# A fused attention and mixture-of-experts layer: the router's gate held still in four column groups, the experts' weights spread over partitions by transfers, and VectorE taking up low parts

## The chip, the cores and the metric

The kernel runs as one program on the 8 cores of one Trainium2 chip, each core with its own 512 of the 4,096 tokens; no core waits for another. The metric is the device time of the slowest core in microseconds. Before the change it is 161.11 us, the median of 3 runs (160.94 to 161.53).

## The reference

The input is 2 sequences of 2,048 tokens with 512 features in float32. Only the second half matters for the change:

```python
x = x + layernorm(attention(layernorm(x)))      # 16 heads of 32, 4 of keys, window 128
y = layernorm(x)
logits = y @ gate_w.T                            # 8 experts
probs = softmax(logits); rw, sel = top_k(probs, 2); rw = rw / rw.sum()
combine = zeros(T, 8).at[token, sel].add(rw)     # two weights per token
down = einsum('td,ebd->teb', y, wd) + bd         # 128 features per expert
h = gelu(down) * combine[:, :, None]
expert_out = einsum('teb,edb->td', h, wu) + combine @ bu
shared = gelu(y @ ws_d.T + bs_d) @ ws_u.T + bs_u
x = x + layernorm(expert_out + shared)
```

Every expert is computed for every token, and the combine weights, zero for all but two experts, switch the others off.

## The kernel before, in words

Each core works on 4 tiles of 128 tokens. There is no scheduler: each engine's program is written out by hand, the engines meet at semaphores, and each engine executes in its written order. TensorE (`pe`) multiplies and transposes, ScalarE (`act`) and VectorE (`dve`) empty PSUM, GpSimd (`pool`) does element work in SBUF, and SyncE (`sp`) issues nearly all transfers.

**Split products.** Large products are done in the type fp32r. Each operand is split in a high part (its value rounded to fp32r, a copy by ScalarE: `down_high`, `up_high`, `h_high`, `x2_high`) and a low part (value minus high part, a subtraction: `down_low`, `up_low`, `h_low`, `x2_low`). Each product is then three matmuls: high by high, high by low, low by high.

**Attention** fills the first 88 us or so: 16 chunks (`SLOTS`) of scores, exponentials, transposes and values. The normalised residual of tile t is turned by `x2_transposes(t)`, so that x2T_hi and x2T_lo hold features on partitions and tokens in the free dimension.

**The feed-forward part** has 9 units (`UNITS`): unit 0 is the shared expert, units 1 to 8 the experts. `down(e, cols)` is 12 matmuls (4 chunks of features by three parts) into one PSUM bank. For units 0 to 5 it is cut in two halves of 256 tokens: `first_tiles` is done while tiles 2 and 3 are still being normalised, `last_tiles` afterwards. ScalarE's `gelu(e)` empties the bank, VectorE's `h_weighted(e)` multiplies by the expert's weight, `h_high(e)` and `h_low(e)` split the result, and `up(e, j)` adds it into one of four output banks, one for each tile j. `wait_up(e)` holds TensorE until the unit's h_low and wu_lo are there. wu_hi, wu_lo, h_hi and h_lo have three buffers (`BUFS`), so that `up_high(e)` waits until `up` of unit e-3 is done. The last three units (6, 7, 8) are summed tile by tile, so that tile 0 is finished while TensorE still works on the others.

**The router.** `logits(j)` holds a tile of x2T still and moves the gate's two parts (16 columns) through it, 8 matmuls a tile, into `c_bank`. VectorE (`router_logits`, `router_ranks`, `router_weights`) finds the two best experts and their weights. `combine_turn` turns these (`comb_rows`) into combT, with experts on partitions. An expert's weight for each token is then needed on all 128 partitions; `spread(e)` gets it with one matmul: a constant matrix `pick`, which selects the expert's rows, by combT, 512 columns. Its result stays in PSUM, and `h_weighted(e)` reads it from there.

After the last unit each tile has a tail: statistics on VectorE, a power on GpSimd (`rsqrt_out`), a shift on ScalarE, the residual sum on VectorE, and a transfer out.

Of the kernel before, what the change touches and what calls it, by code (L numbers as in the profile page):

```python
# [7 lines left out]
ALU = mybir.AluOpType  # L8
# [4 lines left out]
P = 128  # L13
# [4 lines left out]
KC = E // P  # L18
# [109 lines left out]
def build(nc, ins, out):  # L128
# [8 lines left out]
    with keep:  # L137
# [5 lines left out]
        gate_raw = sb(keep, "gate_raw", [P, KC, EXPERTS])  # L143
        gate = sb(keep, "gate_parts", [P, KC, 2 * EXPERTS], F32R)
# [45 lines left out]
        h_hi, h_lo = sf("h_hi", [BOT, BUFS, OWN], F32R), sf("h_lo", [BOT, BUFS, OWN], F32R)  # L190
        lg, ex, rank, comb = (sf(n, [P, TILES, EXPERTS]) for n in ("lg", "ex", "rank", "comb"))
# [7 lines left out]
        pick = sf("pick_sb", [P, EXPERTS, P], F32R)  # L199
# [119 lines left out]
        def _(sp):  # L319
# [20 lines left out]
            sp.dma_start(gate_raw[:, :, :], ins["gate"]).then_inc(ld_gate, 16)  # L340
# [15 lines left out]
            sp.dma_start(b_raw[:, :], ins["b_up"]).then_inc(ld_up, 16)  # L356
# [12 lines left out]
        def _(pe):  # L369
# [180 lines left out]
            def logits(j):  # L550
# [6 lines left out]
                if j == TILES - 1:  # L557
                    last.then_inc(logits_full, 1)
# [878 lines left out]
```

## Time and profile before

| | |
|---|---|
| median of 3 runs | 161.11 us |
| profiled execution, its own time | 160.06 us |
| its span on the slowest core (core 0) | 158.3 us |
| spans of the 8 cores | 156.4 to 158.3 us |
| mean granted TensorE clock, core 0 | 0.984 |
| busy: TensorE, VectorE, ScalarE, GpSimd | 91%, 66%, 56%, 42% |

The span runs from the first to the last instruction of a core, and 1.8 us of the profiled execution's time lie around it. Times in the profile's rows are microseconds from the start of the span. PE is TensorE's matmuls, PEld its weight loads, DVE VectorE, ACT ScalarE, POOL GpSimd, SPq SyncE's queue. A matmul's duration in a row includes the time in which it drains while the next one runs; what a matmul costs in a stream is the distance between starts. A row with xN holds N instructions from its start on. A row on a stretch (A:B) has the stretch's length, then busy time and instructions of PE, PEld, DVE, ACT and POOL, TensorE's granted clock as a share of 2.4 GHz, the transfers' share and GB/s.

### The profile page before, as it was taken

Reading aid. Unit: us, or ns where it says so; the run is one execution under the profiler, and the core shown is the slowest. Engines: PE = TensorE matmul, PEld = TensorE weight load, DVE = VectorE, ACT = ScalarE, POOL = GpSimd, SP = SyncE. Lnnn points to the kernel's source line nnn. Section 1 sums busy time; section 2 is a strip of 40 time slices with the busy share of each in tenths; the row PEclk is TensorE's granted clock in tenths of the full one; section 3 lists DMA queues with packets and bytes.
Section 4 is the critical chain, followed back from the end, with each engine's and each line's share of the span. In section 5 each row is a group of like instructions: output and inputs, shape, how many; then the busy total and the mean of one; then the engine's idle time right before and its main releaser. Section 6 shows DMA issues by size and latency. Waiting matters only on the chain.

```text
span 158.3 us, 3194 instructions; the slowest of 8 cores (156.4 to 158.3 us)
## 1 busy us (share of the span) xinstructions
PE 144.6 (91%) x1146; PEld 116.8 (74%) x1146; DVE 104.7 (66%) x335; ACT 89.2 (56%) x237; POOL 66.4 (42%) x75
## 2 busy tenths in 40 slices
PE   6997978988999999998879899999999999999960
PEld 5765867855897758875558589899998888887840
DVE  2776699796548887669883675746855413358593
ACT  3246647989864776949993542023875245555141
POOL 0355598553294754501376141130482130551152
PEclk9999999999999999999987999999999999999997
DMA  4899991000000000599920000240000000000033
GB/s 149 130 251 197 279 330 56 0 2 4 4 0 0 0 4 4 130 414 289 298 71 0 0 0 4 66 133 6 0 0 0 0 0 0 0 4 0 0 129 136
DMA packets 4895, 12.24 MB, mean 77 GB/s; under 512 B 1024, under 2 KB 2048, under 8 KB 4496
## 3 DMA queue, kind: packets, MB, share of 16 engines
q1 hardware_dynamic: 4736, 11.51, 25.2%
q0 software_dynamic: 144, 0.52, 1.1%
q8 instruction: 9, 0.15, 0.4%
q14 instruction: 6, 0.05, 0.1%
HBM read 10.99 MB, written 1.05 MB: 76 GB/s over the span
## 4 chain that ended last, share of the span: by engine, by line
PE 65%; DVE 7%; POOL 7%; DMA 5%; ACT 5%; SPq 4%; issue 3%; POOLq 1%; DVEq 0%; ACTq 0%
PE t_bank L596 10%; PE s_bank L572 9%; DMA w_raw<-w_q 5%; PE s_bank L440 5%; PE y_bank L478 5%; PE t_bank L572 5%; PE t_bank L449 4%; PE t_bank L453 3%; PE y_bank L488 3%; ACT probs L717 3%; PE y_bank L596 3%; PE y_bank L491 3%; PE y_bank L494 2%; PE s_bank L554 2%; PE t_bank L391 2%
## 5 line engine op out<-in xcount | busy, mean ns | idle before, releaser
L717 ACT ACTIVATE probs<-s_bank,neg_max 128x208 f32<-128x208 f32 x64 | 27.4, 440 | 12.8 <-DVE neg_max L1101 9.1
L1101 DVE CUSTOM_DVE_ANT_0 s_bank<-s_bank,mask_sb 128x208 f32<-128x208 f32 x64 | 22.0, 407 | 4.3 <-PE s_bank L440 4.3
L990 POOL TENSOR_TENSOR wu_lo<-wu_raw,wu_hi 128x512 fp32r<-128x512 f32 x8 | 10.3, 1294 | 25.8 <-ACT wu_hi L668 17.2
L440 PE MATMUL s_bank<-kT,qT 32*64 32x208 f32 x256 | 12.9, 359 | 4.0 <-ACT probs L717 2.6
L717 ACT ACTIVATION_READ_ACCUMULATOR probs<-s_bank,neg_max 128x1 f32 x64 | 13.5, 211 | 0.0
L440 PEld LDWEIGHTS s_bank<-kT,qT 32*64 32x64 f32 x256 | 5.1, 129 | 9.2 <-ACT probs L717 3.8
L572 PE MATMUL s_bank<-x2T_hi,wd_hi 128*128 128x256 f32 (+1 forms) x36 | 11.7, 326 | 0.0
L1301 DVE TENSOR_TENSOR h_sb<-g_sb,s_bank 128x512 f32<-128x512 f32 x8 | 5.4, 684 | 9.4 <-PE s_bank L589 9.4
L572 PE MATMUL s_bank<-x2T_lo,wd_hi 128*128 128x256 f32 (+1 forms) x36 | 11.5, 319 | 0.0
L572 PE MATMUL s_bank<-x2T_hi,wd_lo 128*128 128x256 f32 (+1 forms) x36 | 11.5, 318 | 0.0
L1092 DVE COPY pT_rest<-t_bank 80x512 f32<-80x512 f32 x16 | 10.7, 670 | 0.9 <-PE t_bank L453 0.9
L596 PE MATMUL t_bank<-wu_hi,h_hi 128*128 128x512 f32 x27 | 10.6, 393 | 0.0
L596 PE MATMUL t_bank<-wu_hi,h_lo 128*128 128x512 f32 x27 | 10.6, 392 | 0.0
L596 PE MATMUL t_bank<-wu_lo,h_hi 128*128 128x512 f32 x27 | 10.6, 392 | 0.0
L449 PE MATMUL t_bank<-ident_sb,probs 128*128 128x128 f32 x64 | 10.5, 287 | 0.0
L449 PEld LDWEIGHTS t_bank<-ident_sb,probs 128*128 128x128 f32 x64 | 6.8, 141 | 4.9 <-issue 4.1
L453 PE MATMUL t_bank<-ident_sb,probs 128*80 128x128 f32 x64 | 10.1, 282 | 0.0
L668 ACT ACTIVATE pT_main<-t_bank 128x512 f32<-128x512 f32 x16 | 9.6, 601 | 0.2 <-PE t_bank L449 0.2
L507 PE MATMUL s_bank<-warm 128*128 128x512 f32 x22 | 8.4, 533 | 1.5 <-DVE warm L1216 1.5
L901 POOL TENSOR_TENSOR w_lo<-w_raw,w_hi 128x512 fp32r<-128x512 f32 x6 | 7.6, 1279 | 4.2 <-ACT w_hi L668 4.2
L1101 DVE DVE_READ_ACCUMULATOR2_ANT neg_max<- 128x1 f32 x64 | 9.1, 142 | 0.0
L843 ACT ACTIVATE g_sb<-s_bank,b_down_sb 128x512 f32<-128x512 f32 x6 | 4.0, 688 | 8.6 <-PE s_bank L572 8.6
(202 smaller groups left out, 404.8 us busy)
## 6 DMA issues: line engine op xcount, KB each, us to landing
wd_raw<-wd SPq DMA_DIRECT2D x1, 2304.0 KB, 10.1
wu_raw<-wu SPq DMA_DIRECT2D x1, 2304.0 KB, 16.7
w_raw<-w_q SPq DMA_DIRECT2D x4, 256.0 KB, 8.1
wo_raw_sb<-wo SPq DMA_DIRECT2D x1, 1024.0 KB, 11.0
x_all<-x_rows SPq DMA_DIRECT2D x3, 256.0 KB, 3.6
out_rows<-x_all SPq DMA_DIRECT2D x3, 256.0 KB, 2.1
cs_sb<-cs SPq DMA_DIRECT2D x2, 272.0 KB, 8.9
w_raw<-w_kv SPq DMA_DIRECT2D x2, 256.0 KB, 7.1
```

The source lines that it names most:

```text
L440: last = nc.tensor.matmul(s_bank[g][h * HALF:(h + 1) * HALF, 0:WINDOW], qT[head, r, group, at:at + HALF], kT[head, WINDOW_AT[b]:WINDOW_AT[ ...
L449: last = nc.tensor.transpose(bank[:, g * P:(g + 1) * P], probs[:, c % 2, g, 0:P], ident[:, :])
L453: last = nc.tensor.transpose(bank[0:REST, g * P:(g + 1) * P], probs[:, c % 2, g, P:WINDOW], ident[:, :])
L478: last = nc.tensor.matmul(y_rows[head, :, h * HALF:(h + 1) * HALF], v[0:keys_in, b, head], pT[0:keys_in, :, at:at + HALF], start=(s == 0), ...
L507: nc.tensor.matmul(s_bank[3][:, :], warm[:, 0:P], warm[:, :], start=True, stop=True)
L572: last = nc.tensor.matmul(down_bank(e)[:, cols], w[:, e % DOWN_BUFS, c, :], x[:, c, cols], start=(i == 0), stop=(i == 3 * KC - 1))
L596: last = nc.tensor.matmul(u_bank[j][:, :], h[:, e % BUFS, tok], w[:, e % BUFS, :], start=(e == 0 and n == 0), stop=(e == UNITS - 1 and n = ...
L668: return nc.scalar.activation(out, in_, ACT.Copy)
L717: nc.scalar.activation(probs[:, c % 2, g, :], s_bank[g][:, 0:WINDOW], ACT.Exp, bias=neg_max[:, c % 2, g:g + 1], scale=-1.0, accum_out=row_ ...
L990: nc.gpsimd.tensor_tensor(wu_lo[:, e % BUFS, :], wu_raw[:, e, :], wu_hi[:, e % BUFS, :].bitcast(F32), ALU.subtract).then_inc(wu_lo_ready, 1)
L1092: nc.vector.tensor_copy(pT_rest[0:REST, c % REP, :], psum_of(use)[0:REST, :]).then_inc(emptied["pr"], 1)
L1101: nc.vector.tensor_tensor_reduce(out=s_bank[g][:, 0:WINDOW], in0=s_bank[g][:, 0:WINDOW], in1=mask_sb[:, c // REP, :], scale=-SCALE, scalar ...
```

## The change

Four things change, all of them in or after the router, but for the gate's preparation.

1. **The gate is held still.** It stays in plain fp32 (its split and the two instructions for it go), 32 columns wide for each chunk of features, with zeros behind the 8 experts. `logits(j)` puts the four chunks in the four groups of 32 columns of TensorE's array and moves the tile's 128 tokens through all of them, first of x2T_hi, then of x2T_lo. The four chunks' sums stand on four groups of partitions of `c_bank`. ScalarE copies them (`move_logits`), four transposes (`logits_turn`) bring tokens on partitions into y_bank, and VectorE adds the four chunks in one reduction. The logits of tile 2 are moved ahead of `down(3)` and the transposes of tile 3; those of tile 3 stand ahead of `down(5)`.
2. **Spread by transfers.** The turned weights get a third, unsplit copy (rows 48 to 55 of `comb_rows`). ScalarE copies it to `comb_plain`, SyncE writes 16 KB to DRAM, waits for that, and issues eight transfers that each read one row of 2 KB onto 128 partitions (256 KB each). The eight `spread` matmuls go, with the 512 KB transfer of `pick`.
3. **Low parts.** GpSimd makes `wu_lo` for units 0 and 1 alone; VectorE makes it for units 2 to 8, behind `h_low` of the unit before.
4. **Waits.** `up(0)` also waits until the logits were read from y_bank, which it writes; combT is waited for ahead of unit 1.

```diff
-        gate_raw = sb(keep, "gate_raw", [P, KC, EXPERTS])
-        gate = sb(keep, "gate_parts", [P, KC, 2 * EXPERTS], F32R)
+        gate = sb(keep, "gate_sb", [P, KC, GROUP])
...
+        lgT = sf("lgT", [P, OWN])
...
+        comb_plain = sf("comb_plain", [CROWS, OWN])
+        comb_wide = sf("comb_wide", [P, EXPERTS, OWN])
...
+        comb_dram = nc.dram_tensor("comb_dram", (EXPERTS, OWN), F32).ap()
...
-            sp.dma_start(gate_raw[:, :, :], ins["gate"]).then_inc(ld_gate, 16)
+            sp.dma_start(gate[:, :, :], ins["gate"]).then_inc(ld_gate, 16)
...
+            sp.wait_ge(comb_out, 1)
+            sp.dma_start(comb_dram, comb_plain[PLAIN_ROWS:PLAIN_ROWS + EXPERTS, :]).then_inc(st_comb, 16)
+            sp.wait_ge(st_comb, 16)
+            for e in range(1, UNITS):
+                sp.dma_start(comb_wide[:, e - 1, :], comb_dram[e - 1].partition_broadcast(P)).then_inc(ld_comb[e - 1], 16)
...
                 wait_emptied(pe, ("x2T", j))
-                for c in range(KC):
-                    for x in (x2T_hi, x2T_lo):
-                        last = nc.tensor.matmul(c_bank[:, j * 2 * EXPERTS:(j + 1) * 2 * EXPERTS], x[:, c, j * P:(j + 1) * P], gate[:, c, :],
-                                                start=(j == 0 and c == 0 and x is x2T_hi), stop=(j == TILES - 1 and c == KC - 1 and x is x2T_lo),
-                                                skip_group_check=True)
-                if j == TILES - 1:
-                    last.then_inc(logits_full, 1)
+                tok = slice(j * P, (j + 1) * P)
+                for x in (x2T_hi, x2T_lo):
+                    for c in range(KC):
+                        last = nc.tensor.matmul(c_bank[c * GROUP:(c + 1) * GROUP, tok], gate[:, c, :], x[:, c, tok].bitcast(F32), start=(x is x2T_hi), stop=(x is x2T_lo),
+                                                tile_position=(0, c * GROUP), skip_group_check=True)
+                last.then_inc(logits_full, 1)
+
+            def logits_turn():
+                pe.wait_ge(lgT_moved, 2)
+                wait_emptied(pe, ("x2T", TILES - 1))
+                for j in range(TILES):
+                    last = nc.tensor.transpose(y_bank[:, j * P:(j + 1) * P], lgT[:, j * P:(j + 1) * P], ident[:, :])
+                last.then_inc(lg_turned, 1)
 
             def down(e, cols=slice(0, OWN)):
                 if e < POOL_DOWN:
...
-            def spread(e):
-                if e in LAST_SPREAD:
-                    pe.wait_ge(g_ready, LAST_SPREAD[e] + 1)
-                elif e > 1:
-                    pe.wait_ge(h_ready, e - 1)
-                nc.tensor.matmul(spread_bank(e)[:, :], pick[:, e - 1, :], combT[:, :], start=True, stop=True).then_inc(c_full, 1)
...
-                if e == UNITS - 1:
-                    pe.wait_ge(last_wu_lo, 1)
+                if e < POOL_UP:
+                    pe.wait_ge(wu_lo_first, e + 1)
                 else:
-                    pe.wait_ge(wu_lo_ready, e + 1)
+                    pe.wait_ge(wu_lo_ready, e - POOL_UP + 1)
                 pe.wait_ge(hl_ready, e + 1)
...
-            pe.wait_ge(gate_lo, 1)
+            pe.wait_ge(ld_gate, 16)
             logits(0)
             logits(1)
             x2_transposes(last - 1)
-            for e in range(1, SPLIT_DOWN):
+            for e in range(1, SPLIT_DOWN - 1):
+                if e == SPLIT_DOWN - 3:
+                    logits(last - 1)
                 if e == SPLIT_DOWN - 2:
                     x2_transposes(last)
                 down(e, first_tiles)
             assert len(used) == len(TURNS)
-            logits(last - 1)
+            pe.wait_ge(lgT_moved, 1)
             logits(last)
+            down(SPLIT_DOWN - 1, first_tiles)
+            logits_turn()
             for e in range(SPLIT_DOWN):
                 if e == SPLIT_DOWN - 1:
                     combine_turn()
                 down(e, last_tiles)
...
-            pe.wait_ge(combT_ready, 1)
-            pe.wait_ge(ld_pick, 16)
-            spread(1)
             for e in range(UNITS - BUFS):
                 if e + SPLIT_DOWN < UNITS:
                     down(e + SPLIT_DOWN)
-                if 0 < e < UNITS - 3:
-                    spread(e + 1)
-                if e == UNITS - 4:
-                    for later in LAST_SPREAD:
-                        spread(later)
                 if e == 0:
                     pe.wait_ge(g_ready, DOWN_BUFS)
+                    pe.wait_ge(lg_ready, 1)
                 if e == 1:
+                    pe.wait_ge(combT_ready, 1)
                     pe.wait_ge(b_up_ready, 1)
                 wait_up(e)
                 for j in range(TILES):
...
+            def move_logits(tiles):
+                cols = slice(tiles.start * P, tiles.stop * P)
+                act.wait_ge(logits_full, tiles.stop)
+                copy(lgT[:, cols], c_bank[:, cols]).then_inc(lgT_moved, 1)
...
-                if c == 7:
-                    act.wait_ge(ld_gate, 16)
-                    copy(gate[:, :, 0:EXPERTS], gate_raw[:, :, :]).then_inc(gate_hi, 1)
...
             up_high(0)
+            move_logits(slice(0, last))
             x2_high(last)
             up_high(1)
+            move_logits(slice(last, TILES))
 
...
+            copy(comb_plain[LOW_ROWS:CROWS, :], c_bank[LOW_ROWS:CROWS, :]).then_inc(comb_out, 1)
             copy(combT[0:CROWS, :], c_bank[0:CROWS, :]).then_inc(combT_ready, 1)
...
-            pool.dma_start(pick[:, :, :], ins["pick"]).then_inc(ld_pick, 16)
...
-            for e in range(1, UNITS - 1):
+            for e in range(1, POOL_UP):
...
-                dve.wait_ge(logits_full, 1)
-                parts = c_bank[:, 0:TILES * 2 * EXPERTS].rearrange("p (j s e) -> p s j e", s=2, e=EXPERTS)
-                steps.mark(nc.vector.tensor_copy(lg[:, :, :], parts[:, 0]))
-                steps.wait()
-                nc.vector.tensor_tensor(lg[:, :, :], parts[:, 1], lg[:, :, :], ALU.add).then_inc(lg_ready, 1)
+                dve.wait_ge(lg_turned, 1)
+                parts = y_bank[:, :].rearrange("p (j c e) -> p j e c", j=TILES, e=GROUP)[:, :, 0:EXPERTS, :]
+                nc.vector.tensor_reduce(lg[:, :, :], parts, AX.X, ALU.add).then_inc(lg_ready, 1)
...
+                steps.mark(nc.vector.tensor_copy(comb_rows[:, :, PLAIN_ROWS:PLAIN_ROWS + n], comb[:, :, :]))
...
-                if c == 8:
-                    dve.wait_ge(gate_hi, 1)
-                    nc.vector.tensor_tensor(gate[:, :, EXPERTS:2 * EXPERTS], gate_raw[:, :, :], gate[:, :, 0:EXPERTS].bitcast(F32), ALU.subtract).then_inc(gate_lo, 1)
...
-                dve.wait_ge(c_full, e)
-                nc.vector.tensor_tensor(h_sb[:, e % BUFS, :], g_sb[:, e % DOWN_BUFS, :], spread_bank(e)[:, :], ALU.mult).then_inc(h_ready, 1)
+                dve.wait_ge(ld_comb[e - 1], 16)
+                nc.vector.tensor_tensor(h_sb[:, e % BUFS, :], g_sb[:, e % DOWN_BUFS, :], comb_wide[:, e - 1, :], ALU.mult).then_inc(h_ready, 1)
...
                 h_weighted(e)
                 h_low(e)
+                up_low(e + 1)
 
             h_weighted(UNITS - 3)
             h_weighted(UNITS - 2)
+            up_low(UNITS - 2)
             h_low(UNITS - 3)
```

TensorE's order as built, around the logits of tile 3: before, they stood behind both first halves of units 4 and 5 (t_bank), as the second group of 16 of these matmuls (the rows are followed by 12 more of the same):

```order
L572 MATMUL t_bank<-x2T_hi,wd_hi 128x256
L572 MATMUL t_bank<-x2T_hi,wd_lo 128x256
L572 MATMUL t_bank<-x2T_lo,wd_hi 128x256
L554 MATMUL s_bank<-gate_parts,x2T_hi 128x16
L554 MATMUL s_bank<-gate_parts,x2T_lo 128x16
L554 MATMUL s_bank<-gate_parts,x2T_hi 128x16
L554 MATMUL s_bank<-gate_parts,x2T_lo 128x16
```

In the changed kernel, the same place, between `down(4)` and `down(5)`:

```order
L587 MATMUL t_bank<-x2T_lo,wd_hi 128x256
L564 MATMUL s_bank<-x2T_hi,gate_sb 32x128 x4
L564 MATMUL s_bank<-x2T_lo,gate_sb 32x128 x4
L587 MATMUL t_bank<-x2T_hi,wd_hi 128x256
L587 MATMUL t_bank<-x2T_hi,wd_lo 128x256
L587 MATMUL t_bank<-x2T_lo,wd_hi 128x256
```

The 16 matmuls of 16 columns that logits of tiles 2 and 3 took together have become eight of 128 columns in four column groups for tile 3 alone, one `down` earlier. Behind `down(5)` the transposes of the logits have come in, ahead of the last halves (s_bank):

```order
L587 MATMUL t_bank<-x2T_lo,wd_hi 128x256
L587 MATMUL t_bank<-x2T_hi,wd_hi 128x256
L587 MATMUL t_bank<-x2T_hi,wd_lo 128x256
L587 MATMUL t_bank<-x2T_lo,wd_hi 128x256
L572 MATMUL y_bank<-ident_sb,lgT 128x128 x4
L587 MATMUL s_bank<-x2T_hi,wd_hi 128x256
L587 MATMUL s_bank<-x2T_hi,wd_lo 128x256
```

So the first half of unit 5 now stands between the logits and their transposes. VectorE's order over the last four units, before (h_sb is `h_weighted`, h_lo `h_low`, wu_lo `up_low`):

```order
L1301 TENSOR_TENSOR h_sb<-g_sb,s_bank 128x512
L1306 TENSOR_TENSOR h_lo<-h_sb,h_hi 128x512
L1301 TENSOR_TENSOR h_sb<-g_sb,s_bank 128x512 x2
L1306 TENSOR_TENSOR h_lo<-h_sb,h_hi 128x512 x2
L1301 TENSOR_TENSOR h_sb<-g_sb,s_bank 128x512
L1158 TENSOR_TENSOR wu_lo<-wu_raw,wu_hi 128x512
L1306 TENSOR_TENSOR h_lo<-h_sb,h_hi 128x512
L1326 BN_STATS st_o<-t_bank 128x6
```

and after:

```order
L1307 TENSOR_TENSOR h_sb<-g_sb,comb_wide 128x512
L1312 TENSOR_TENSOR h_lo<-h_sb,h_hi 128x512
L1168 TENSOR_TENSOR wu_lo<-wu_raw,wu_hi 128x512
L1307 TENSOR_TENSOR h_sb<-g_sb,comb_wide 128x512 x2
L1168 TENSOR_TENSOR wu_lo<-wu_raw,wu_hi 128x512
L1312 TENSOR_TENSOR h_lo<-h_sb,h_hi 128x512 x2
L1307 TENSOR_TENSOR h_sb<-g_sb,comb_wide 128x512
L1168 TENSOR_TENSOR wu_lo<-wu_raw,wu_hi 128x512
L1312 TENSOR_TENSOR h_lo<-h_sb,h_hi 128x512
```

The low part of the next unit's wu has come in behind each h_lo, and that of unit 7 stands between the two products of units 6 and 7 and their low parts.

## Rows read from the trace of the kernel before

**Rows 1.** The page, busy time of each engine, its share of the span and its instructions.

```profile
PE 144.6 (91%) x1146; PEld 116.8 (74%) x1146; DVE 104.7 (66%) x335; ACT 89.2 (56%) x237; POOL 66.4 (42%) x75
```

**Rows 2.** Busy time by stretch: both logits visits; the units from up(0) on.

```profile
95.59:97.29 1.70, 1.70 (x17) 1.70 (x15) 1.43 (x3) 0.00 (x0) 0.00 (x0) 1.00 0.04 10
...
106.02:107.72 1.70, 1.70 (x18) 1.70 (x17) 0.00 (x0) 0.00 (x0) 0.00 (x0) 1.00 0.28 101
...
119.84:148.13 28.29, 28.29 (x124) 23.00 (x123) 12.58 (x17) 13.19 (x22) 7.76 (x6) 1.00 0.00 1
```

**Rows 3.** Timeline of VectorE: the last tile's statistics.

```profile
152.91 0.70 DVE L1326 BATCH_NORM_STATS2 st_o<-y_bank 128x6 f32<-128x512 f32 x1
```

**Rows 4.** Timeline of TensorE: start, duration, line; transposes of tiles 2 and 3.

```profile
97.29 0.66 PE L501 MATMUL t_bank<-ident_sb,xn 128*128 128x128 f32 x4
97.70 0.36 PE L572 MATMUL s_bank<-x2T_hi,wd_hi 128*128 128x256 f32 x1
...
101.97 0.28 PE L572 MATMUL t_bank<-x2T_lo,wd_hi 128*128 128x256 f32 x1
102.44 0.66 PE L501 MATMUL y_bank<-ident_sb,xn 128*128 128x128 f32 x4 [0.19 <-DVE xn L1029]
103.04 0.39 PE L572 MATMUL t_bank<-x2T_hi,wd_hi 128*128 128x256 f32 x1
```

**Rows 5.** Timeline of TensorE: values of tile 3, in four column groups, and their neighbours.

```profile
88.48 0.63 PE L460 MATMUL t_bank<-ident_sb,inv_rows 128*128 128x128 f32 x4 [0.63 <-DVE x2T_lo L1149]
89.04 0.64 PE L478 MATMUL y_bank<-pT_main,v_main 128*32 128x256 f32 x8
...
90.37 0.62 PE L478 MATMUL y_bank<-pT_rest,v_rest 80*32 80x256 f32 x8
90.91 0.39 PE L572 MATMUL s_bank<-x2T_hi,wd_hi 128*128 128x256 f32 x1
91.13 0.28 PE L572 MATMUL s_bank<-x2T_hi,wd_lo 128*128 128x256 f32 x1
```

**Rows 6.** Timeline of TensorE: scores of a chunk, in 32-row and 64-column groups.

```profile
61.26 0.61 PE L440 MATMUL s_bank<-kT,qT 32*64 32x208 f32 x16
61.80 0.66 PE L449 MATMUL t_bank<-ident_sb,probs 128*128 128x128 f32 x4
```

**Rows 7.** Timeline of TensorE: unit 1's first matmul; the last spreads, up(5), unit 6.

```profile
125.53 0.39 PE L594 MATMUL t_bank<-b_up_parts,combT 128*128 128x512 f32 x1
...
140.94 0.86 PE L589 MATMUL s_bank<-combT,pick_sb 128*128 128x512 f32 x3
141.63 0.40 PE L596 MATMUL t_bank<-wu_hi,h_hi 128*128 128x512 f32 x1
...
144.45 0.47 PE L596 MATMUL t_bank<-wu_hi,h_hi 128*128 128x512 f32 x1
```

**Rows 8.** Timeline of ScalarE: the copy of combT, and wu_hi of unit 7.

```profile
115.63 0.59 ACT L668 ACTIVATE combT<-s_bank 64x512 fp32r<-64x512 f32 x1 [1.19 <-PE s_bank L581]
...
141.14 0.63 ACT L668 ACTIVATE wu_hi<-wu_raw 128x512 fp32r<-128x512 f32 x1 [0.82 <-PE y_bank L596]
```

**Rows 9.** Timeline of VectorE: unit 2's product and low part; the last units.

```profile
125.80 0.69 DVE L1301 TENSOR_TENSOR h_sb<-g_sb,s_bank 128x512 f32<-128x512 f32 x1 [2.11 <-PE s_bank L589]
127.19 0.69 DVE L1306 TENSOR_TENSOR h_lo<-h_sb,h_hi 128x512 fp32r<-128x512 f32 x1 [0.70 <-ACT h_hi L668]
...
142.83 1.47 DVE L1306 TENSOR_TENSOR h_lo<-h_sb,h_hi 128x512 fp32r<-128x512 f32 x2
```

**Rows 10.** Issues of transfers: count, KB of one, median us from issue to landing.

```profile
wd_raw<-wd SPq DMA_DIRECT2D x1, 2304.0 KB, 10.1
wu_raw<-wu SPq DMA_DIRECT2D x1, 2304.0 KB, 16.7
...
out_rows<-x_all SPq DMA_DIRECT2D x3, 256.0 KB, 2.1
...
b_raw<-b_up SPq DMA_DIRECT2D x1, 256.0 KB, 2.7
```

More of the change, by code:

```diff
@@ L30 @@
 POOL_DOWN = 4
+POOL_UP = 2
 DOWN_SLOTS = {13: [0], 14: [1], 15: [2, 3]}
 CROWS = 64
-LOW_ROWS = 32
+GROUP = 32
+LOW_ROWS, PLAIN_ROWS = 32, 48
 E_HALVES = [slice(0, E // 2), slice(E // 2, E)]
@@ L198, in build @@
         ve_o, rs_o, shift_o = (sf(n, [P, TILES]) for n in ("ve_o", "rs_o", "shift_o"))
-        pick = sf("pick_sb", [P, EXPERTS, P], F32R)
+        comb_plain = sf("comb_plain", [CROWS, OWN])
+        comb_wide = sf("comb_wide", [P, EXPERTS, OWN])
         b_raw = sf("b_raw", [P, E])
@@ L226, in build @@
         ld_cs0, ld_cs1, ld_mask = [sem(f"ld_cs0_{n}") for n in range(2)], sem("ld_cs1"), [sem(f"ld_mask{n}") for n in range(2)]
-        ld_wd, ld_wu, ld_up, ld_pick, st_out = (sem(n) for n in ("ld_wd", "ld_wu", "ld_up", "ld_pick", "st_out"))
+        ld_wd, ld_wu, ld_up, st_comb, st_out = (sem(n) for n in ("ld_wd", "ld_wu", "ld_up", "st_comb", "st_out"))
+        ld_comb = [sem(f"ld_comb{e}") for e in range(1, UNITS)]
+        comb_out = sem("comb_out")
+        comb_dram = nc.dram_tensor("comb_dram", (EXPERTS, OWN), F32).ap()
         w_hi_ready, w_lo_ready = sem("w_hi_ready"), [sem(f"w_lo_ready{m}") for m in range(PARTS)]
-        wo_hi_ready, wo_lo_ready, pool_set, gate_hi, gate_lo = (sem(n) for n in ("wo_hi_ready", "wo_lo_ready", "pool_set", "gate_hi", "gate_lo"))
+        wo_hi_ready, wo_lo_ready, pool_set = (sem(n) for n in ("wo_hi_ready", "wo_lo_ready", "pool_set"))
         t_full, s_full, y_full = sem("t_full"), sem("s_full"), sem("y_full")
@@ L989, in up_low @@
                 pool.wait_ge(wu_hi_ready, e + 1)
-                nc.gpsimd.tensor_tensor(wu_lo[:, e % BUFS, :], wu_raw[:, e, :], wu_hi[:, e % BUFS, :].bitcast(F32), ALU.subtract).then_inc(wu_lo_ready, 1)
+                nc.gpsimd.tensor_tensor(wu_lo[:, e % BUFS, :], wu_raw[:, e, :], wu_hi[:, e % BUFS, :].bitcast(F32), ALU.subtract).then_inc(wu_lo_first, 1)
             pool.wait_ge(comb_ready, 1)
@@ L1353, in shape_constants @@
     f = np.float32
-    pick = np.zeros((P, EXPERTS, P), f)
-    for e in range(EXPERTS):
-        pick[[e, EXPERTS + e], e] = 1
     lower = np.broadcast_to(np.tril(np.ones((EXPERTS, EXPERTS), f), -1), (P, EXPERTS, EXPERTS)).copy()
-    return dict(ident=np.eye(P, dtype=f), pick=pick, lower=lower)
+    return dict(ident=np.eye(P, dtype=f), lower=lower)
 def core_constants(first):
@@ L1407, in shared_arrays @@
     arrays["wu"] = np.concatenate([ffn["ws_u"][None], ffn["wu"]]).transpose(2, 0, 1)
-    arrays["gate"] = ffn["gate_w"].reshape(EXPERTS, KC, P).transpose(2, 1, 0)
+    arrays["gate"] = np.zeros((P, KC, GROUP), ffn["gate_w"].dtype)
+    arrays["gate"][:, :, 0:EXPERTS] = ffn["gate_w"].reshape(EXPERTS, KC, P).transpose(2, 1, 0)
     arrays["b_down"] = np.concatenate([ffn["bs_d"][None], ffn["bd"]]).T
```

12 lines of the change are left out of this document (4 added, 8 removed).

## The prediction

> **What bounds the kernel now.** I read the page first: TensorE is busy 91% of the span, the next engine 66% [rows 1]. Then the stretches: from 119.84 to 148.13 us, and in both visits to the logits, TensorE never idles at a granted clock of 1.00, that is 2.4 GHz [rows 2]. The chain of waits and TensorE's timeline agree: from the start of the feed-forward part there is one real wait, for tile 3's normalised rows. down(3) starts its last matmul, of 256 columns, at 101.97. In the last stretch 124 matmuls of 512 columns take 28.29 us, 0.228 each [rows 2]; half of that is 0.12 at most, so down(3) is through at 102.09; the transposes start at 102.44 [rows 4]. That is 0.35 us, and the array starts cold behind it: four transposes take 0.60 to the next matmul there and 0.41 where nothing was waited for (97.29 to 97.70) [rows 4]. VectorE takes up the last tile's statistics at 152.91, as TensorE ends [rows 3]; everything behind that is a tail that the change doesn't touch. So what leaves TensorE's stream after 95.59 shortens the span, as long as nobody else becomes late.
>
> **Part 1, the logits: 0.85 us less.** Before: two visits of 1.70 [rows 2], the second followed by a start of down that is 0.08 slower than steady (estimate; 90.91 to 91.13 against 0.12 in [rows 5] shows 0.10 of the same), and the wait and cold start of 0.35 + 0.19. Sum 4.02.
>
> After, the nearest row is the values of attention: also fp32, 128 deep, 32 columns held, four column groups, 256 columns moved. A set of four column groups, recorded as eight matmuls, repeats every (90.37 - 89.04) / 3 = 0.44 us [rows 5]. Half as many columns give 0.22, and a tile has two sets (hi, lo): 0.44 a tile, 1.75 for four. This takes the streaming to be the limit. The bound from below is the same 0.44, since nothing in the rows streams fp32 faster; the bound from above is that the eight recorded matmuls need 0.44 however short they are, thus 0.88 a tile. I take the low end: the scores push 16 recorded matmuls through in 0.54 us [rows 6], 34 ns each, so a set of eight at 27 ns is close to a rate that is shown, and those 0.54 include filling and draining.
>
> Entering and leaving the column groups costs too. Entering: the four transposes ahead of the values take 0.56 (88.48 to 89.04) instead of 0.44, 0.12 more. Leaving: the last set should end at 90.81, down starts at 90.91, and its second matmul comes 0.22 later instead of 0.12: 0.20 [rows 5]. The Trainium skill (TensorEngine Tiling (Array Packing), Key Properties) says that changing the tiling mode drains the array; it gives the direction, and without it the sum would gain 0.89 more; the rows show that it is paid. Three visits: tiles 0 and 1 together 0.12 + 0.10 (transposes follow), tiles 2 and 3 at 0.32 each: 0.86. The four new transposes cost 0.44 and 0.10 to restart down. Sum 1.75 + 0.86 + 0.54 = 3.15. That leaves 0.87; I use 0.85.
>
> Does the wait of 0.35 really go? x2_transposes(2) starts 0.6 earlier, since the first visit takes 0.12 + 0.88 + 0.10 = 1.10 instead of 1.70; VectorE's chain from x2_low(2) to tile 3's rows moves with it, to about 101.8. TensorE gets there at 97.29 - 0.6 + 0.41 + 1.53 + 1.44 + 0.76 (logits of tile 2) + 1.44 = 102.27. So the rows are there first, and the logits of tile 2 fill the hole. Tile 3's x2_low then ends near 104.1 and down(4) near 104.2: just hidden, and if it were 0.1 late it costs 0.1. logits_turn waits for ScalarE's copy, but down(5), 1.5 us, covers it. The two gate instructions in attention stand in no chain of waits: 0, at most 0.1 gained.
>
> **The router** gets its logits at about 107.1 instead of 108, has one reduction for two instructions and one copy more, and is done 0.8 earlier. combine_turn comes 0.84 earlier too, so TensorE, which waits nowhere there now, doesn't then.
>
> **Part 2, spread: 1.84 us less.** Three spreads take 141.63 - 140.94 = 0.69, 0.23 each [rows 7]; eight go. TensorE is solid around all of them.
>
> The price is latency. After combine_turn, ScalarE copies comb_plain first: by combT's row 115.63 + 0.59, less 0.84, ready at 115.4 [rows 8]. The write to DRAM: below 2.1 us, which 256 KB take out of SBUF; I take 2.1, so 117.5. The first 256 KB read: b_raw, the same size and direction, lands after 2.7 [rows 10]: 120.2. h_weighted to the end of h_low is 127.19 + 0.69 - 125.80 = 2.1 [rows 9]: 122.3. TensorE wants unit 1 at 125.53 - 0.84 - 0.46 = 124.2 (unit 1's first matmul starts at 125.53 now [rows 7]). 1.9 us of slack. Behind the waiting h_weighted(1) on VectorE stand h_low(1), up_low(2) and down_low(8), which TensorE wants at 128 or later; down_low(7) is ahead of it. gelu(7) on ScalarE waits for h_low(1), also with slack. Later rows land at least as fast as one unit (2.7 us) uses them up: 2,304 KB follow each other out of the same queue in about 16.7 - 10.1 + 0.4 = 7.0 us, so 256 KB in 0.8 [rows 10]. SyncE's queue holds nothing else until the output.
>
> ScalarE's extra copy comes ahead of combT, gelu(4), wd_hi(7) and gelu(5). Five operations at 0.5 to 0.6 each from 114.8 end at 117.8; up(0), which starts at 119.84 now [rows 2], wants gelu(5) at 118.8.
>
> **Part 3, low parts: 0.25 us more.** Six low parts at 0.69 add 4.1 to VectorE's 12.58 in 28.29 us [rows 2, 9]: no bound. They stand behind h_low, while wu_hi needs only `up` of three units before: two units of slack, except at the end. There TensorE takes units 6 and 7 together. Call T the end of up(4), 140.94. wu_hi(7) starts at T + 0.20 [rows 8], and one handover to VectorE takes half of 127.19 - 125.80, 0.7 [rows 9]: up_low(7) at T + 0.9, then h_low(6) and h_low(7), 0.69 + 1.47, overlapping by 0.1: T + 2.95. TensorE, which had 0.69 of spreads here, now wants them at T + 2.73 (12 matmuls at 0.2275). Now, h_low ends at 144.30 and TensorE starts at 144.45, 0.09 late [rows 7, 9]; with the same 0.15 of handover it starts at T + 3.1, 0.35 late. Net loss 0.25. If VectorE is faster than the rows here, it is 0; if ScalarE's h_high(7) is late too, 0.6.
>
> **Sum.** -0.85 - 1.84 + 0.25 = -2.4. The profiled execution's span goes from 158.3 to 155.9, its time from 160.06 to 157.6. The median of the runs shown is 1.05 above that execution; the same difference gives 161.11 - 2.4 = **158.7 us**. No-change means within 0.5%, 0.8 us, about what a measurement of this kernel can tell.
>
> **Rivals.**
> - *Logits bound by issue.* Short matmuls can't be fed faster than the values show: 0.88 a tile, 1.75 more: 160.5. For it: no row has fp32 sets of 0.22. Against: 34 ns in the scores. The Trainium skill (TensorE: Matmul & The Clock Gate, "Wait — 56ns, not 53.3ns?") has a harder form: with hardware decode off the sequencer spends about 62 ns on each matmul, and that binds when the array's work is shorter. At 62 ns, 16 recorded matmuls would be 1.0 a tile, an estimate of 2.2 more in all and 160.9; the scores' 34 ns in [rows 6] speak against its holding here. Chance 0.11 for both.
> - *Tail not collected.* The last three spreads (0.69) were cover for ScalarE and VectorE; if all of it turns into a wait, the loss is 0.7 instead of 0.25: 159.1. Chance 0.13.
> - *Slower: the broadcasts land together.* If the queue serves the eight transfers side by side, the first one lands with the last: 1.9 + 8 x 0.8 = 8.3 us instead of 2.7. Unit 1 is then late by 5.6 - 1.9 = 3.7, and 161.11 - 2.4 + 3.7 = 162.4. For it: nobody needs to finish first. Against: wd lands 6.6 us ahead of wu, though issued 0.4 apart [rows 10], so the queue works in order. It decides once the first landing comes more than 1.9 + 2.4 = 4.3 us late, 7 us after issue. Chance 0.07.
> - *Column groups don't overlap with this operand.* 1.75 a tile instead of 0.44, 5.2 more: 163.9. The values show overlap with the same shape. Chance 0.02.
> - *The change does nothing*: savings lost in waits that I don't see, 161. Chance 0.04.
>
> **Chances.** Forecast 0.63 (own range 158.0 to 159.4), tail not collected 0.13, issue-bound 0.11, slower 0.09, nothing 0.04. Faster: 0.63 + 0.13 + 0.05 of the issue case = 0.81; same: 0.06 + 0.04 = 0.10; slower 0.09. The range 157.9 to 160.6 takes in the first three and leaves out about 0.15.
>
> **What the profile would show.** Logits: a tile every 0.44, the transposes of tile 3 without a wait, the last halves starting near 106.9 (107.72 now). No matmul between down(6) and up(0); the first comb_wide landing near 120 and before 122, VectorE's wait for it off TensorE's path. A hole of 0.2 to 0.4 on TensorE between up(5) and unit 6. The last statistics at 150.5 instead of 152.91. I am wrong if TensorE waits at unit 1, if sets take 0.44, or if attention comes out other than before by more than 0.3.

## The result, and the profile after

| | before | after |
|---|---|---|
| median of 20 runs each, one chip | 161.01 us | 160.02 us |
| range | 160.42 to 163.08 | 159.58 to 162.03 |
| ratio, 95% interval | | 0.9947 [0.9927, 0.9968] |

The change makes the kernel about 0.9 us faster, against 2.4 forecast. In some executions of any of these kernels the cores of one die run at a lower clock and the time is longer; the ratios leave these out, and they are not the ratios of the medians. The profiled execution took 159.81 us. Its spans by core come first:

```profile
core 0: 154.9 us, clock 0.991
core 1: 158.0 us, clock 0.988
core 2: 154.5 us, clock 0.989
core 3: 157.8 us, clock 0.987
core 4: 157.3 us, clock 0.997
core 5: 156.2 us, clock 0.979
core 6: 157.7 us, clock 0.986
core 7: 154.5 us, clock 0.993
```

The slowest core is now core 1. The page's busy times of it answer to [rows 1], and the second fence is the view of TensorE's waits from 90 us on (us in total, times, longest):

```profile
PE 142.4 (90%) x1174; PEld 113.7 (72%) x1174; DVE 106.0 (67%) x340; ACT 90.2 (57%) x239; POOL 58.9 (37%) x68
```

```profile
PE t_bank L602 <- DVE h_lo L1312: 1.6, 1, 1.6
```

A core arrives at tile 3's values between 87.1 and 91.8 us, core by core over all the profiles here, because attention takes longer or shorter. So I measure each core from the start of tile 3's values (row one of [rows 5], without its transposes) to the start of the last statistics [rows 3], and call this the **stretch**. Before, it is 152.91 - 89.04 = 63.9 us, and 63.8 to 63.9 on all cores. After, on core 1 and core 7, in the timelines of TensorE and VectorE:

```profile
89.62 0.64 PE L486 MATMUL y_bank<-pT_main,v_main 128*32 128x256 f32 x8
...
152.64 0.70 DVE L1334 BATCH_NORM_STATS2 st_o<-y_bank 128x6 f32<-128x512 f32 x1
```

```profile
87.90 0.64 PE L486 MATMUL y_bank<-pT_main,v_main 128*32 128x256 f32 x8
...
149.11 0.70 DVE L1334 BATCH_NORM_STATS2 st_o<-y_bank 128x6 f32<-128x512 f32 x1
```

Core 7 takes 61.2, as do cores 0, 2 and 5: 2.65 less, a little more than I forecast. Core 1 takes 63.0, core 3 63.2, core 6 62.8, core 4 62.0. The time is that of the slowest core, and these four are the slow ones. TensorE's timeline of core 1 shows where the 1.8 us went:

```profile
124.54 0.40 PE L587 MATMUL s_bank<-x2T_lo,wd_hi 128*128 128x512 f32 x1
126.51 0.47 PE L602 MATMUL t_bank<-b_up_parts,combT 128*128 128x512 f32 x1 [1.57 <-DVE h_lo L1312]
126.82 0.40 PE L604 MATMUL t_bank<-wu_hi,h_hi 128*128 128x512 f32 x1
```

It wants unit 1 at about 124.8 and gets it at 126.51, with a slow restart behind. SyncE's timeline and VectorE's say what it waited for:

```profile
115.82 0.34 SPq L361 DMA_DIRECT2D comb_dram<-comb_plain  x1
117.40 4.56 SPq L364 DMA_DIRECT2D comb_wide<-comb_dram  x8
```

```profile
124.29 0.69 DVE L1307 TENSOR_TENSOR h_sb<-g_sb,comb_wide 128x512 f32<-128x512 f32 x1 [5.88 <-DMA comb_wide<-comb_dram]
125.67 0.69 DVE L1312 TENSOR_TENSOR h_lo<-h_sb,h_hi 128x512 fp32r<-128x512 f32 x1 [0.69 <-ACT h_hi L674]
```

The eight broadcasts are issued from 117.40 on, and the first weights are there at 124.2. The view of the tile comb_wide has the time from issue to landing of the eight transfers, each counted from its own issue, for core 1 and then core 7:

```profile
DMA to landing us min/median/max: 6.8/7.6/8.1
```

```profile
DMA to landing us min/median/max: 3.1/6.2/8.7
```

They land one after another. The same view of core 1, narrowed to its first and then to its last transfer:

```profile
L364 SPq DMA_DIRECT2D comb_wide<-comb_dram x1: 347/347/347, 117.4 to 117.4; - x1
DMA to landing us min/median/max: 6.8/6.8/6.8
```

```profile
L364 SPq DMA_DIRECT2D comb_wide<-comb_dram x1: 697/697/697, 121.3 to 121.3; - x1
DMA to landing us min/median/max: 7.6/7.6/7.6
```

So the first lands at 124.2 and the eighth at 128.9, which is one each 0.67 us. In both profiles of the changed kernel the first transfer has the smallest time of its core, and the minimum is its.

TensorE's wish of 124.8, less 2.2 from the start of h_weighted to unit 1 (124.29 to 126.51), is a product that starts at 122.6: a first landing up to 5.2 us after issue costs nothing. The minima by core are 3.9, 6.8, 4.7, 7.0, 5.9, 4.1, 6.7, 3.1, and the waits are 1.6, 1.8, 0.6 and 1.4 us on cores 1, 3, 4 and 6 and none elsewhere: each is the landing less 5.2, within 0.1. The changed kernel run once more (e11) gives minima of 5.9, 4.0, 3.2, 7.6, 3.3, 6.7, 4.0, 5.9 and waits of 0.6, 2.3, 1.5 and 0.6 on cores 0, 3, 5 and 7.

The logits came out as forecast. TensorE's timeline of core 1:

```profile
96.24 0.42 PE L564 MATMUL s_bank<-x2T_hi,gate_sb 128*32 128x128 f32 x8
96.48 0.40 PE L564 MATMUL s_bank<-x2T_lo,gate_sb 128*32 128x128 f32 x8
96.70 0.40 PE L564 MATMUL s_bank<-x2T_hi,gate_sb 128*32 128x128 f32 x8
96.92 0.40 PE L564 MATMUL s_bank<-x2T_lo,gate_sb 128*32 128x128 f32 x8
97.25 0.66 PE L509 MATMUL t_bank<-ident_sb,xn 128*128 128x128 f32 x4
...
102.68 0.29 PE L587 MATMUL t_bank<-x2T_lo,wd_hi 128*128 128x256 f32 x1
102.81 0.60 PE L509 MATMUL y_bank<-ident_sb,xn 128*128 128x128 f32 x4
```

A set of eight recorded matmuls starts every 0.22 to 0.24, 28 ns each, where the two tiles took 1.70 before [rows 2]. The transposes of tile 3 (102.81) follow `down` at once, where 0.35 were lost [rows 4].

### The profile page after: what moved, and what is told of

Its sections match the earlier page's. It is cut to its first block, busy times and chain, and to the rows that moved or that the text cites. A ratio compares the mean times of both kernels' runs of the same rounds, so it can differ in the third digit from the quotient of the medians.

```text
span 158.0 us, 3262 instructions; the slowest of 8 cores (154.5 to 158.0 us)
## 1 busy us (share of the span) xinstructions
PE 142.4 (90%) x1174; PEld 113.7 (72%) x1174; DVE 106.0 (67%) x340; ACT 90.2 (57%) x239; POOL 58.9 (37%) x68
## 4 chain that ended last, share of the span: by engine, by line
PE 64%; DVE 11%; ACT 6%; DMA 5%; POOL 5%; issue 4%; POOLq 1%; DVEq 0%; ACTq 0%
PE t_bank L604 9%; PE s_bank L587 7%; PE y_bank L486 5%; PE t_bank L587 5%; DMA comb_wide<-comb_dram 4%; PE s_bank L515 4%; PE s_bank L448 4%; PE t_bank L457 4%; ACT probs L723 4%; PE y_bank L496 3%; PE y_bank L499 3%; PE t_bank L461 3%; PE y_bank L502 2%; PE y_bank L604 2%; PE t_bank L399 2%
## 5 line engine op out<-in xcount | busy, mean ns | idle before, releaser
L1015 POOL TENSOR_TENSOR rs_o<-ve_o,minus_half 128x1 f32<-128x1 f32 x4 | 3.7, 922 | 33.3 <-DVE ve_o L1338 33.3
L515 PE MATMUL s_bank<-warm 128*128 128x512 f32 x22 | 8.9, 560 | 1.4 <-DVE warm L1225 1.4
L1312 DVE TENSOR_TENSOR h_lo<-h_sb,h_hi 128x512 fp32r<-128x512 f32 x8 | 5.4, 690 | 6.5 <-ACT h_hi L674 6.5
L461 PE MATMUL t_bank<-ident_sb,probs 128*80 128x128 f32 x64 | 9.6, 273 | 0.0
L1307 DVE TENSOR_TENSOR h_sb<-g_sb,comb_wide 128x512 f32<-128x512 f32 x8 | 5.4, 685 | 5.9 <-DMA comb_wide<-comb_dram 5.9
L674 ACT ACTIVATE h_hi<-h_sb 128x512 fp32r<-128x512 f32 x8 | 4.9, 625 | 7.4 <-DVE h_sb L1307 7.4
```

What stands on the lines that cost most here:

```text
L461: last = nc.tensor.transpose(bank[0:REST, g * P:(g + 1) * P], probs[:, c % 2, g, P:WINDOW], ident[:, :])
L515: nc.tensor.matmul(s_bank[3][:, :], warm[:, 0:P], warm[:, :], start=True, stop=True)
L674: return nc.scalar.activation(out, in_, ACT.Copy)
```

## The experiments

Each was timed beside the kernel before, which took 160.65 us with e1 to e4, 160.84 with e5 to e8 and 161.50 with e9 to e12. All have 6 or 12 executions but e11, which has one. The ratios are to the kernel before. "First landing" is the time from issue to landing of the transfer issued first.

**e1: distinct rows.** My first question was whether eight transfers of 256 KB simply need so long.

```diff
-sp.dma_start(comb_wide[:, e - 1, :], comb_dram[e - 1].partition_broadcast(P))
+sp.dma_start(comb_wide[:, e - 1, :], ins["b_up"])      # 128 rows of 2 KB
```

> The changed kernel, but each of the eight transfers reads 128 different rows of 2 KB (the biases' array, 256 KB) instead of one row 128 times; so the products are weighted by other numbers than the combine weights. Size, count and queue stay. If it is the one row, read 128 times over by each of two neighbouring cores, that is slow: first landing 2.7 to 3.5 us after issue on every core, all eight through in 7 us, no wait of TensorE at unit 1, ratio to the kernel before about 0.985. If eight transfers simply share the engines side by side, or if any traffic of the neighbouring core slows them: landings as in the changed kernel (3 to 7 us for the first), ratio 0.995.

158.74 us, ratio 0.9891 [0.9838, 0.9944]. First landings 2.6 to 3.4 us on all eight cores, no wait, stretch 61.2. Size and number of transfers are the same, so it is not their volume. The products are weighted by other numbers here, with the same shapes. The source also is an input and not the fresh scratch tensor, which e5 takes apart. What is left is the one row that is read 128 times.

**e2: the first alone.**

```diff
             for e in range(1, UNITS):
+                if e == 2:
+                    sp.wait_ge(ld_comb[0], 16)
                 sp.dma_start(comb_wide[:, e - 1, :], ...)
```

> The changed kernel, but SyncE waits for unit 1's broadcast to land before it issues the other seven. If the eight disturb each other inside a core: first landing 2.7 to 3.1 us on all cores, TensorE's wait at unit 1 gone, ratio 0.985. If the single row is slow to read, or the neighbouring core's traffic is the cause: the first still lands after 4 to 6 us on the later core of a pair, ratio 0.990 to 0.995.

158.39 us, ratio 0.9874 [0.9816, 0.9931]. No core waits, stretch 61.1 to 61.2. The edit gives back what was lost. The first lands after 4.2, 4.3, 4.5, 4.7, 3.3, 4.2, 3.3 and 3.4 on cores 0 to 7, so even alone it is slower than the 2.7 that I took, but within the 5.2 that are free. The view of comb_wide on core 3, narrowed to the transfer issued first:

```profile
L366 SPq DMA_DIRECT2D comb_wide<-comb_dram x1: 341/341/341, 117.2 to 117.2; - x1
DMA to landing us min/median/max: 4.7/4.7/4.7
```

The edit holds back the other seven on every core, so it doesn't tell a core's own seven from those of its neighbour.

**e3: unit 1 by a matmul**, units 2 to 8 by transfers.

```diff
+            spread(1)                                   # pick by combT, as before
...
-            for e in range(1, UNITS):
+            for e in range(2, UNITS):
                 sp.dma_start(comb_wide[:, e - 1, :], ...)
```

> The changed kernel, but unit 1's weights are spread by the old matmul (with its selection matrix loaded again) and only units 2 to 8 by transfers. If the late first landing is what the kernel lost: one matmul more (0.23 us), unit 2 has 2.7 + 0.9 + 2.7 us more time than unit 1 had, no wait of TensorE there; 158.9 to 159.1, ratio 0.986 to 0.988. If something else ate the gain, such as attention or the tail: ratio 0.995 as in the changed kernel.

158.88 us, ratio 0.9897 [0.9849, 0.9946], stretch 61.5 to 61.6: 0.3 more than e2, for a spread of 0.23. The first of the seven still lands after 3.2 to 6.2, and nobody needs it then.

**e4: the gate alone**, part 1 on the kernel before.

> The kernel before with the gate's part alone: stationary gate in four column groups, the moved order of the logits, their transposes; all eight spreads by matmul, low parts on GpSimd as before. My sum says 0.85 us less: ratio 0.9947. If the column groups' gain is given back at the router or later: ratio 1.000.

160.06 us, ratio 0.9981 [0.9940, 1.0022], stretch 63.1. TensorE's timeline and VectorE's, core 0:

```profile
88.96 0.64 PE L479 MATMUL y_bank<-pT_main,v_main 128*32 128x256 f32 x8
...
152.06 0.70 DVE L1338 BATCH_NORM_STATS2 st_o<-y_bank 128x6 f32<-128x512 f32 x1
```

152.06 - 88.96 = 63.10 against 63.87: part 1 is worth 0.8. The timing alone would not have told it from nothing; the stretch does.

**e5: a row of an input** instead of the scratch tensor, still one row 128 times.

```diff
-comb_dram[e - 1].partition_broadcast(P)
+ins["b_up"][e - 1].partition_broadcast(P)
```

> Edit: each of the eight transfers broadcasts a row of the input b_up (2 KB, read 128 times) instead of a row of the scratch tensor that was just written; the write and its wait stay, the experts' weights are replaced by other numbers. Theory A (one 2 KB row read 128 times by eight transfers side by side): the first landing comes 3 to 8 us after its issue as in the changed kernel, four cores or so wait at unit 1, ratio near 0.995. Theory B (the scratch tensor was just written, and its first reads are slow): the first lands after 2.6 to 3.4 us on every core as with distinct rows, no core waits, 158.7 us, ratio 0.989.

158.68 us, ratio 0.9854 [0.9808, 0.9900]. First landings 3.2 to 5.1, median 3.7: between e1 and the changed kernel, with the largest just below the 5.2 that decide. The stretch is 61.2 on five cores and 61.4 on core 1, whose landing is the 5.1. On cores 4 and 5 it is 61.7 and 61.8, without a wait at unit 1: there the granted clock is 0.81 between 126 and 128 us. So repeating a row delays here too, though less. Whether the fresh scratch tensor adds to it one profile can't say.

**e6: eight copies of each row** in DRAM, each read 16 times.

```diff
-comb_dram: (EXPERTS, OWN)
+comb_dram: (EXPERTS, COPIES, OWN)                      # COPIES = 8
```

> Edit: the write to DRAM puts down eight copies of each expert's row (128 KB), and each transfer reads them 16 times each. Theory A (repeated reads of one row): 16 reads instead of 128 bring the first landing from 3 to 8 us down towards the 2.6 to 3.4 of distinct rows, the write takes up to 0.5 us more, no core waits at unit 1, about 158.8 us, ratio 0.990. Rival C (the eight transfers simply share the queues, whatever they read): first landings stay at 3 to 8 us, ratio near 0.995 or worse by the longer write.

159.91 us, ratio 0.9929 [0.9891, 0.9967]. The first landings are 3.4 to 4.0 on the eight cores, so 16 reads of a row are nearly harmless. But the gain is spent on the write. SyncE's timeline, core 1:

```profile
113.47 0.86 SPq L362 DMA_DIRECT2D comb_dram<-comb_plain  x1
118.05 4.96 SPq L365 DMA_DIRECT2D comb_wide<-comb_dram  x8
```

4.6 us from the write's issue to the first read's, against 1.6 (115.82 to 117.40). The write reads 128 KB out of eight partitions. TensorE waits 1.1 to 1.7 us at unit 1, stretch 62.5 to 63.1. I had put the longer write at 0.5 at most, which was wrong.

**e7: straight out of SBUF**, no DRAM between.

```diff
-comb_dram[e - 1].partition_broadcast(P)
+comb_plain[row:row + 1, :].unsqueeze(1).to_broadcast([1, P, OWN])
```

> Edit: no DRAM in between; each transfer reads one partition's row of comb_plain 128 times straight out of SBUF. The write and its wait (1.5 to 2.1 us) go. Theory A as a matter of DRAM alone: the first lands 2.6 to 3.4 us after an issue at about 115.8, no wait at unit 1, 158.7 us. Theory A', one source of 2 KB is slow wherever it lies: first landing 6 to 9 us after issue, at 122 to 125 us, so the earlier issue just about makes up for it: waits of 0 to 2 us at unit 1, 159 to 160.5 us. All reads come out of one partition, so A' may well be worse than with DRAM, where it costs up to 2 us more than the kernel before.

209.72 us, ratio 1.3029 [1.2971, 1.3088]. Tile comb_wide on core 1 (durations in ns, minimum, median and maximum; first and last start; landings):

```profile
L362 SPq DMA_DIRECT2D comb_wide<-comb_plain x8: 517/9366/9872, 118.0 to 164.4; - x8
L1305 DVE TENSOR_TENSOR h_sb<-g_sb,comb_wide x8: 691/692/693, 130.1 to 194.6; 128x512 f32<-128x512 f32 x8
...
DMA to landing us min/median/max: 12.0/31.5/32.9
```

The first 256 KB out of one partition land after 12.0 us. The products, each of which waits for its transfer, run from 130.1 to 194.6, one each 9.2 us, which is some 28 GB/s. The direction of A' was right and its size far off: of the two sources tried for a repeated row, DRAM is by far the faster.

**e8: e2 with the low parts back on GpSimd.**

```diff
-POOL_UP = 2
+POOL_UP = 8                                            # and no up_low on VectorE but unit 8's
```

> Edit: the first transfer alone, as in e2, and all low parts of wu but the last back on GpSimd, as before. It prices part 3. My forecast had the low parts on VectorE cost 0.25 us in the hole ahead of unit 6: then from tile 3's values to the last statistics this takes 61.0 us against 61.2 with them on VectorE, and the time is about 0.2 below e2 (158.2, ratio 0.986), hard to tell from it. Rival: GpSimd, which then has 8 low parts and the tail's work, is later than VectorE was, and the stretch takes 61.2 or more; or VectorE's load was a bound after all and it falls below 60.8.

160.97 us, ratio 1.0010 [0.9968, 1.0052], stretch 63.3 to 63.4: 2.2 more than e2, where I expected 0.2 less. The groups of VectorE from 119 to 150 us (count, busy us, mean ns), in e8:

```profile
L1309 DVE TENSOR_TENSOR h_sb<-g_sb,comb_wide 128x512 f32<-128x512 f32 x8 | 10.9, 1378 | 4.2 <-DMA comb_wide<-comb_dram 4.2
```

Each product took 684 to 687 ns in the kernel before, in e2 and in the changed kernel, and takes 1,378 here on average. The timelines of VectorE and GpSimd, core 0, show why:

```profile
132.82 1.80 DVE L1309 TENSOR_TENSOR h_sb<-g_sb,comb_wide 128x512 f32<-128x512 f32 x1
135.31 0.69 DVE L1314 TENSOR_TENSOR h_lo<-h_sb,h_hi 128x512 fp32r<-128x512 f32 x1 [0.70 <-ACT h_hi L676]
```

```profile
132.78 1.29 POOL L1002 TENSOR_TENSOR wu_lo<-wu_raw,wu_hi 128x512 fp32r<-128x512 f32 x1 [3.76 <-ACT wu_hi L676]
```

The product that starts with GpSimd's subtraction (132.78 to 134.07) ends 0.55 after it. Before, its second operand was in PSUM. VectorE's timeline of the kernel before has two products, and GpSimd's has a subtraction in the middle of them:

```profile
141.44 1.29 DVE L1301 TENSOR_TENSOR h_sb<-g_sb,s_bank 128x512 f32<-128x512 f32 x2 [0.93 <-PE s_bank L589]
```

```profile
141.85 1.31 POOL L990 TENSOR_TENSOR wu_lo<-wu_raw,wu_hi 128x512 fp32r<-128x512 f32 x1 [0.16 <-ACT wu_hi L668]
```

The two take 1.29 together, beside the subtraction, as the same pair does where GpSimd is idle (1.28 on core 1 of the changed kernel, from 140.92). In e8 this pair, of units 6 and 7, takes 3.49, and TensorE gets unit 6 late:

```profile
141.84 0.39 PE L606 MATMUL y_bank<-wu_hi,h_lo 128*128 128x512 f32 x1
144.05 0.47 PE L606 MATMUL t_bank<-wu_hi,h_hi 128*128 128x512 f32 x1 [1.82 <-DVE h_lo L1314]
```

The Trainium skill (SBUF — State Buffer, "SBUF: two separate sides") says that VectorE and GpSimd share a pair of ports which the first holds for its whole instruction, and that an operation of VectorE with two inputs in SBUF is among those that take it against an operation of GpSimd that reads SBUF. The trace agrees: 3.49 for the pair against 1.29, and 1.80 for a single one against 0.69.

**e9: parts 1 and 3 without part 2.** The spreads stay matmuls.

> Edit: parts 1 and 3 of the change without part 2. Spreads stay matmuls, so each product still reads the weights from PSUM; VectorE makes wu's low parts from the third on. It prices part 3 without the transfers. Two theories of the 2.2 us that e8 lost. Port: a product of two operands in SBUF waits for GpSimd's subtraction to end, a product with one operand in PSUM doesn't; then moving the low parts here changes nothing but my tail term: from tile 3's values to the last statistics 63.1 to 63.4 us (63.1 in e4), ratio 0.997 to 1.000. Rival: GpSimd's low parts were a burden by themselves; then this stretch falls by 0.5 or more, to 62.6 or below.

161.94 us, ratio 1.0029 [0.9986, 1.0072], stretch 63.3 on all cores, 0.2 more than e4. With e2, e4 and e8 this makes four cases. With products out of PSUM the stretch is 63.1 with the low parts on GpSimd and 63.3 with them on VectorE; with products out of SBUF it is 63.4 and 61.2. GpSimd's low parts were no burden as long as the product read PSUM, so what e8 lost comes from the product's two operands in SBUF. Part 3 by itself costs 0.2.

**e10: only the first transfer reads distinct rows**, the seven behind it one row each.

> Edit: the first of the eight transfers reads 128 distinct rows (the input b_up), the other seven read one row 128 times as in the changed kernel; unit 1's weights are replaced by other numbers. Theory own row: the first landing is late because its own 128 reads hit one row; it now comes after 2.6 to 3.4 us on all cores, nobody waits at unit 1, 158.7 us. Theory others' rows: the seven behind it, slow at their single rows, hold the queue's engines; the first landing stays at 3 to 7 us with waits at unit 1 on the later core of a pair, 159.5 to 160 us.

159.11 us, ratio 0.9841 [0.9780, 0.9903], no wait, stretch 61.2 everywhere. The first landings are 2.6 to 3.5 on seven cores and 4.9 on core 7. So on seven cores it is the transfer's own repeated reads, not the seven others, that make the first late. Core 7 issues 2.7 us after core 6, its neighbour, whose seven one-row transfers are then on their way; there something else does delay it, by some 2 us.

**e11: the changed kernel again.**

> The changed kernel once more, unedited, for the spread of its landings. If the pattern is a property of the kernel, the first landing is at 3 to 7 us again, the later core of each pair (0 and 1, 2 and 3, 4 and 5, 6 and 7) has the later one, and PE waits 0.5 to 2 us at unit 1 on two to four cores. If it was a chance of one execution, all eight are near 3 to 4 us.

As told above: minima of 3.2 to 7.6, waits on four cores.

**e12: e2, and the tail reordered.**

```diff
             for e in earlier:
                 wait_up(e)
-            for j in range(2):
-                for e in earlier:
+                for j in range(2):
                     up(e, j)
...
-            up_low(UNITS - 2)
             h_low(UNITS - 3)
+            up_low(UNITS - 2)
```

> Edit: e2 (the first transfer alone) and, in the tail, unit 6's two tiles before unit 7 is waited for on TensorE, with h_low(6) ahead of unit 7's low part on VectorE. If the hole ahead of unit 6 (0.2 to 0.3 us) is there because TensorE waits for unit 7 too early, it goes: from tile 3's values to the last statistics 60.9 to 61.0 us against 61.2, about 158.2 us, ratio 0.986. Rival: ScalarE's h_high(6), behind the copy of wu_hi(7), is what comes last, and the hole stays; 61.2.

158.81 us with the kernel before at 161.50, ratio 0.9851 [0.9805, 0.9897]. Stretch 60.9 to 61.0. Unit 6 follows up(5) without a hole, as the timeline of core 0 shows:

```profile
141.81 0.39 PE L606 MATMUL y_bank<-wu_hi,h_lo 128*128 128x512 f32 x1
142.03 0.39 PE L606 MATMUL t_bank<-wu_hi,h_hi 128*128 128x512 f32 x1
```

By the stretch this is the fastest version, 2.9 us under the kernel before; the timings don't tell it from e2. Its first transfers, alone as in e2, land after 3.1 to 4.5.

## Why the prediction was wrong, step by step

- **Logits, -0.85.** Measured 0.8 less (e4). Sets of 0.22 and the vanished wait of tile 3 came as worked out, and entries and exits nearly: entering at tile 3 takes 0.36 from the last matmul of down (0.21 at tile 2, core 7). The 0.89 that the prediction gives as the gain if entering and leaving cost nothing is 0.86 by its own terms. combine_turn comes 1.00 earlier than before instead of 0.84; 0.2 of it is given back later. The rival "bound by issue" is gone: 28 ns for each recorded matmul.
- **Spreads, -1.84.** From e9 to e2 the stretch falls by 2.1. That is 0.26 a spread instead of 0.23, of which 0.07 in all is a smaller hole at the tail.
- **Low parts and tail, +0.25.** Measured 0.2 (e9 less e4). In the changed kernel unit 6 starts 0.20 late and restarts 0.08 slower. What I didn't see is what this part is for: without it, part 2 loses 2.2 (e8). I priced part 3 as an independent term, and it isn't one.
- **The step that failed: "The first 256 KB read: b_raw, the same size and direction, lands after 2.7".** It is the term of the broadcast's latency, mis-sized. It lands after 3.1 to 7.0 us (3.2 to 7.6 in e11). The row I took had the same bytes, but from 128 rows, and no seven others behind it. With distinct rows it holds (e1: 2.6 to 3.4); with one row read alone it is 3.3 to 4.7 (e2); with one row and eight transfers at once it is up to 7.6. The write took 1.6 and not 2.1, so a landing up to 5.2 after issue is free, where I had 2.7 + 1.9 = 4.6. The consequence is a sign that the prediction had named: TensorE waits at unit 1.
- **The rival "the broadcasts land together".** It did not happen, though its sign, a late first landing, did. By it the first lands with the last. On core 1 the first lands at 124.2 and the last at 128.9, and in both profiles of the changed kernel the eight land in the order of their issue on every core. So "the queue works in order" held, and the late first transfer is a case that neither the forecast nor a rival had. The Trainium skill (DMA: Bandwidth & Descriptors, "Queues, rings and completion order") says that completion is not first in, first out for an issuing engine; these traces show none out of order. The price of 3.7 was above what was seen: the wait is the landing less 5.2, at most 2.3.
- **The sum.** -0.8 + 0.2 - 2.1 = -2.7 on a core without the wait, against 1.9 to 2.4 in the times of e1, e2 and e10 (ratios 0.984 to 0.989), in which attention's arrival varies too. Core 1's stretch is 1.8 longer, and with that -2.7 becomes -0.9. That this is also the measured difference is in part luck, since which core is hit, by how much, and how late it arrives change from run to run: e11, the same kernel, took 161.51.

**What stays open** is why some cores are hit. In both profiles of the changed kernel, in seven of the eight pairs of cores (0 and 1, 2 and 3, 4 and 5, 6 and 7), the core that issues later on its own clock also has the later first landing; in the eighth both issue at 115.9. The same holds in all twelve pairs of e2, e3 and e5, and in seven of the eight of e8 and e12. It isn't the time of issue alone: in e11 core 4 issues at 117.7 and waits 3.3 for its first, core 3 issues at 117.4 and waits 7.6. And in the profile of the result the first four transfers of cores 0, 2, 5 and 7, the earlier ones of their pairs, land 0.5 to 0.9 apart, and then none lands for 3.4 to 4.6 us, as if another were served. The Trainium skill (HBM Reference, "Specifications (TRN2)") says that the two cores of a pair share one domain of HBM and its bandwidth. That fits, but no run here kept one core of a pair quiet, so a contention in pairs is argued and not shown. It would explain why the loss is so costly: it falls on the core that is late already.

## What to carry to other kernels

When a transfer's latency is taken from a row, its access pattern has to match as well as its size: how many different source rows, how many transfers at once, and whether one partition or many. Price the slack on the slowest core, and have the first of several broadcasts issued alone when somebody waits for it. When an operand moves from PSUM to SBUF, ask which engine runs beside the instruction that reads it: two parts of a change may only pay together.

## What the runs showed that I had not expected

- The first 256 KB broadcast of one partition's row out of SBUF takes 12.0 us; of one row in DRAM, issued alone, 3.3 to 4.7 (e2).
- Where each of eight transfers reads a 2 KB row of DRAM 128 times, the first lands after 3.1 to 7.6 us, depending on the core; with 16 reads a row it lands after 3.4 to 4.0, with distinct rows after 2.6 to 3.4. They land in order, whatever the first takes.
- A product of two SBUF operands takes 1.80 us instead of 0.69 beside a subtraction on GpSimd; with one operand in PSUM it isn't slowed.
